# Mixture kernel: biases and expert weights in long rows, slot rows normalised by three engines and turned by halves

### Which function is being tuned?

```python
def mixture(x, slot_embeds, Wg, bg, Wu, bu, Wd, bd):
    x  = layernorm(x) * norm_g + norm_b
    se = (layernorm(slot_embeds) * slot_g + slot_b) * scale      # 1024 slots of 128
    logits   = einsum('nd,esd->nes', x, se)
    dispatch = softmax(logits, over tokens)
    combine  = softmax(logits, over all slots)
    slots = einsum('nd,nes->esd', x, dispatch)
    gate  = gelu(slots @ Wg + bg);  up = slots @ Wu + bu
    eout  = (gate * up) @ Wd + bd
    return einsum('ns,so->no', combine, eout)

x = x + 0.5 * mixture(layernorm(x), ...)
x = x + linear_attention(layernorm(x))
x = x + 0.5 * mixture(layernorm(x), ...)
x = x + 0.5 * ffn(layernorm(x)); x = x + favor_attention(layernorm(x)); x = x + 0.5 * ffn(layernorm(x))
```

### Which lines change?

The host lays out `bgu` and `bd` as two long rows (even and odd experts), and `wx` so that a pair of experts is one row of 6 KB on each partition. The biases are issued after the second pair. The gain and bias rows of the token norm leave `early` and get a load of their own. The first half's slot rows are normalised two by GpSimd and two by ScalarE, the second half's two by VectorE and two by ScalarE; all use the form x * r + shift. Four turned tiles fill one PSUM bank, which ScalarE evicts at once, 512 wide.

```diff
-SLOT_BANKS = ((2, 3), (6, 7))
+SLOT_BANK = (2, 3)
-DVE_ROWS = (3, 2)
+ROWS_BY = ("PPAA", "VVAA")
-WARM = {"start": 16, ...
+WARM = {"start": 14, ...
             for t in range(ST):
-                sp.dma_start(wx[:, 2 * t:2 * t + 2, :], ins["wx"].rearrange("e p w -> p e w")[:, 2 * t:2 * t + 2, :])\
-                    .then_inc(sem(f"ld_pair{t}"), 16)
-                if t == 0:
-                    for e in range(2):
-                        rows = slice(e * SLOTS, e * SLOTS + SLOTS)
-                        for dst, name in ((bgu_bc, "bgu"), (bd_bc, "bd")):
-                            sp.dma_start(dst[rows], ins[name].rearrange("(t e) o -> e t o", e=2)[e].partition_broadcast(SLOTS))\
+                sp.dma_start(wx[:, 2 * t:2 * t + 2, :].rearrange("p e w -> p (e w)"), ins["wx"][t]).then_inc(sem(f"ld_pair{t}"), 16)
+                if t == 1:
+                    for dst, name in ((bgu_bc, "bgu"), (bd_bc, "bd")):
+                        for e in range(2):
+                            rows = slice(e * SLOTS, e * SLOTS + SLOTS)
+                            sp.dma_start(dst[rows].rearrange("p t o -> p (t o)"), ins[name][e].partition_broadcast(SLOTS))\
                                 .then_inc(sem("ld_biases"), 16)
...
# GpSimd
-            for h in range(2):
+            def slot_deviation(h):
                 pool.wait_ge(sem("slot_var"), h + 1)
...
-                if h == 0:
-                    reciprocal_deviation("m0")
+            def slot_norms(h):
+                pool.wait_ge(sem("slot_shift"), h + 1)
+                for t in rows_of(h, "P"):
+                    pool.tensor_scalar(slot_rows[:, t, :], slot_rows[:, t, :], slot_r[:, 1, t:t + 1], slot_stat[:, t, 0:1], ALU.mult, ALU.add)\
+                        .then_inc(sem(f"slot_normP{h}"), 1)
+            slot_deviation(0)
+            reciprocal_deviation("m0")
+            slot_norms(0)
+            slot_deviation(1)
             affine_rows("m0")
...
# TensorE
-                        if k == 1:
+                        if k == 2:
                             turn_slot_rows(1)
-                        pe.wait_ge(sem(f"slot_t{k // 2}"), k % 2 + 1)
+                        pe.wait_ge(sem("slot_t"), k // 2 + 1)
...
# ScalarE
+                    act.dma_start(norm_rows[:], ins["norm_rows"]).then_inc(sem("ld_rows"), 16)
...
+                def slots_turned_out(h):
+                    act.wait_ge(sem("slot_turned"), h + 1)
+                    act.activation(slot_t[:, h * 512:h * 512 + 512], ps[:, SLOT_BANK[h], :], ACT.Identity,
+                                   bias=slot_col[:, 1:2], scale=slot_col[:, 0:1]).then_inc(sem("slot_t"), 1)
...
-                    last_rows(0)
+                    slot_norms(0)
                     tokens_out(0)
                     tokens_out(1)
-                    last_rows(1)
                     act.wait_ge(sem("slot_col"), 2)
-                    for k in range(2):
-                        act.wait_ge(sem("slot_turned"), SH + 2 * k + 2)
-                        act.activation(slot_t[:, 512 + k * SEQ:512 + k * SEQ + SEQ], ps[:, SLOT_BANKS[1][k], 0:SEQ], ACT.Identity,
-                                       bias=slot_col[:, 1:2], scale=slot_col[:, 0:1]).then_inc(sem("slot_t1"), 1)
+                    slots_turned_out(0)
+                    slot_norms(1)
+                    slots_turned_out(1)
...
# VectorE
                     slot_moments(0)
                     normalise(st)
+                    slot_shift(0)
+                    slot_columns()
+                    scaled(st)
                     slot_moments(1)
-                    slot_columns()
-                    slot_shift(0)
-                    scaled(st)
-                    slot_norms(0)
                     slot_shift(1)
-                    dve.wait_ge(sem("slot_col"), 2)
-                    for k in range(2):
-                        dve.wait_ge(sem("slot_turned"), 2 * k + 2)
-                        dve.tensor_scalar(slot_t[:, k * SEQ:k * SEQ + SEQ], ps[:, SLOT_BANKS[0][k], 0:SEQ], slot_col[:, 0:1], slot_col[:, 1:2],
-                                          ALU.mult, ALU.add).then_inc(sem("slot_t0"), 1)
                     slot_norms(1)
...
# host
+    pairs = lambda m: m.reshape(ST, 2, -1).transpose(1, 0, 2).reshape(2, -1)
+        "bgu": pairs(np.concatenate([a["L0_ffn_bg"], a["L0_ffn_bu"]], 1)),
+        "bd": pairs(a["L0_ffn_bd"]),
+        .reshape(ST, 2, P, EW).transpose(0, 2, 1, 3).reshape(ST, P, 2 * EW),
```

More of the change, by code:

```diff
@@ L52 @@
 MIXTURE_TILES = 13056
-SLOT_BANKS = ((2, 3), (6, 7))
+SLOT_BANK = (2, 3)
 DISP_BANK = (4, 5, 6, 4)
 SUM_BANK = (7, 5, 7, 5)
-DVE_ROWS = (3, 2)
+ROWS_BY = ("PPAA", "VVAA")
 CHECKS = (2, 3, 5, 6)
 LEAD = 4
-WARM = {"start": 16, "m0": 10, "la_features": 2, "la_kv": 2, "la_sums": 3, "la": 0, "m1": 10, "f0": 4, "fa_sums": 3, "fa": 8}
+WARM = {"start": 14, "m0": 10, "la_features": 2, "la_kv": 2, "la_sums": 3, "la": 0, "m1": 10, "f0": 4, "fa_sums": 3, "fa": 8}
 STAGES = ("m0", "la", "m1", "f0", "fa", "f1")
@@ L86, in columns @@
     return at
-N_EARLY = columns(EARLY, (("ident", P), ("norm_g", 1), ("norm_b", 1), ("slot_g", 1), ("slot_b", 1), ("scale", 1), ("norm_rows", 2 * D)))
+N_EARLY = columns(EARLY, (("ident", P), ("norm_g", 1), ("norm_b", 1), ("slot_g", 1), ("slot_b", 1), ("scale", 1)))
 N_LATE = columns(LATE, (("wqkv", 3 * D), ("wproj", D), ("headmask", D), ("bproj", D), ("bo", D), ("fw", 4 * D),
@@ L137, in build @@
         ident_r = sb("ident_r", [P, P], F32R)
+        norm_rows = sb("norm_rows", [P, 2 * D])
         half_power = sb("half_power", [P, ST // 2])
@@ L241, in build, with rows_of @@
         SH = ST // 2
+        def rows_of(h, engine):
+            return [h * SH + j for j in range(SH) if ROWS_BY[h][j] == engine]
         @block.sync
@@ L271, in affine_rows @@
             def affine_rows(st):
-                gain, bias = (early_col("norm_rows")[:, k * D:k * D + D].unsqueeze(1).broadcast_to([P, PER, D]) for k in range(2))
+                gain, bias = (norm_rows[:, k * D:k * D + D].unsqueeze(1).broadcast_to([P, PER, D]) for k in range(2))
                 if st == "m0":
-                    pool.wait_ge(sem("ld_early"), 16)
+                    pool.wait_ge(sem("ld_rows"), 16)
                 pool.wait_ge(*reached(f"{st}_z", PER))
@@ L330, in turn_slot_rows @@
             def turn_slot_rows(h):
[L332 to L337, removed]
+                for j in range(SH):
+                    who = ROWS_BY[h][j]
+                    pe.wait_ge(sem(f"slot_norm{who}{h}"), ROWS_BY[h][:j + 1].count(who))
+                    mm = turn(ps[:, SLOT_BANK[h], half(j)], slot_rows[:, h * SH + j, :])
+                mm.then_inc(sem("slot_turned"), 1)
             def moe_tensor(st):
@@ L674, in moe_scalar, with slot_norms @@
                     act.copy(ident_r[:], ident).then_inc(sem("ident_r"), 1)
-                def last_rows(h):
+                def slot_norms(h):
                     act.wait_ge(sem("slot_shift"), h + 1)
-                    for t in range(h * SH + DVE_ROWS[h], h * SH + SH):
+                    for t in rows_of(h, "A"):
                         act.activation(slot_rows[:, t, :], slot_rows[:, t, :], ACT.Identity, bias=slot_stat[:, t, 0:1], scale=slot_r[:, 1, t:t + 1])\
-                            .then_inc(sem(f"slot_last{h}"), 1)
+                            .then_inc(sem(f"slot_normA{h}"), 1)
+                def slots_turned_out(h):
+                    act.wait_ge(sem("slot_turned"), h + 1)
+                    act.activation(slot_t[:, h * 512:h * 512 + 512], ps[:, SLOT_BANK[h], :], ACT.Identity,
+                                   bias=slot_col[:, 1:2], scale=slot_col[:, 0:1]).then_inc(sem("slot_t"), 1)
                 def tokens_out(i):
@@ L855, in slot_norms @@
             def slot_norms(h):
[L857 to L860, removed]
+                dve.wait_ge(sem("slot_shift"), h + 1)
+                for t in rows_of(h, "V"):
+                    dve.tensor_scalar(slot_rows[:, t, :], slot_rows[:, t, :], slot_r[:, 1, t:t + 1], slot_stat[:, t, 0:1], ALU.mult, ALU.add)\
+                        .then_inc(sem(f"slot_normV{h}"), 1)
             def slot_shift(h):
                 dve.wait_ge(sem("slot_rstd"), h + 1)
-                cut = slice(h * SH + DVE_ROWS[h], h * SH + SH)
+                cut = slice(h * SH, h * SH + SH)
                 dve.scalar_tensor_tensor(slot_stat[:, cut, 0], slot_stat[:, cut, 0], -1.0, slot_r[:, 1, cut], ALU.mult, ALU.mult)\
@@ L1114, in arrange @@
     early = {"ident": np.eye(P, dtype=f), "norm_g": column(a["L0_ffn_norm_g"]), "norm_b": column(a["L0_ffn_norm_b"]),
-             "slot_g": column(a["L0_ffn_slot_g"]), "slot_b": column(a["L0_ffn_slot_b"]), "scale": np.broadcast_to(a["L0_ffn_scale"], (D, 1)),
-             "norm_rows": np.concatenate([repeat(a["L0_ffn_norm_g"]), repeat(a["L0_ffn_norm_b"])], 1)}
+             "slot_g": column(a["L0_ffn_slot_g"]), "slot_b": column(a["L0_ffn_slot_b"]), "scale": np.broadcast_to(a["L0_ffn_scale"], (D, 1))}
```

(8 more changed lines are left out.)

### What did one profiled run look like?

How to read it: one execution, slowest core, us unless ns; L and a number is a source line. 1 busy time by engine, 2 the same in 40 slices (tenths; PEclk the granted TensorE clock), 3 DMA queues, 4 the chain that set the end, 5 groups by cost and what they waited for, 6 DMA issues and landing times.

```text
span 157.9 us, 2301 instructions; the slowest of 8 cores (147.6 to 157.9 us)
## 1 busy us (share of the span) xinstructions
PE 139.8 (89%) x819; PEld 92.5 (59%) x819; DVE 85.1 (54%) x248; ACT 69.5 (44%) x170; POOL 15.4 (10%) x27
## 2 busy tenths in 40 slices
PE   6829996388799988869999999998999899989994
PEld 2217784012357745538862457756999457638993
DVE  0685680333265274568778578374541577576321
ACT  3033878211133503148575313505777254617860
POOL 0351000000001040370000000020000400020000
PEclk9975999855599999999888888888888888888888
DMA  4999999999999993000000000000000000000001
GB/s 120 198 201 168 209 190 224 401 289 309 347 378 308 353 339 156 0 0 0 0 4 0 0 0 0 6 0 4 4 0 0 0 0 6 0 4 4 0 0 33
DMA packets 6493, 16.80 MB, mean 106 GB/s; under 512 B 336, under 2 KB 3024, under 8 KB 6096
## 3 DMA queue, kind: packets, MB, share of 16 engines
q1 hardware_dynamic: 5776, 13.60, 31.8%
q0 software_dynamic: 144, 2.62, 4.9%
q10 hardware_dynamic: 560, 0.40, 1.0%
HBM read 16.49 MB, written 0.13 MB: 105 GB/s over the span
## 4 chain that ended last, share of the span: by engine, by line
PE 57%; DMA 13%; SPq 12%; DVE 7%; ACT 4%; POOL 2%; issue 2%; POOLq 0%; DVEq 0%
DMA wx<-in_wx 13%; PE ps L530 11%; PE ps L418 8%; PE ps L453 6%; PE ps L441 6%; PE ps L316 6%; SPq L249 6%; SPq L255 5%; PE ps L575 3%; PE ps L383 3%; PE ps L561 2%; ACT disp_t L654 2%; PE ps L522 1%; POOL rstd_f L269 1%; PE ps L525 1%
## 5 line engine op out<-in xcount | busy, mean ns | idle before, releaser
L418 PE MATMUL ps<-wx,slots_t 128*64 128x512 f32 x64 | 22.3, 792 | 6.0 <-DMA wx<-in_wx 6.0
L934 DVE SCALAR_TENSOR_TENSOR gate_up<-ps,rz_s,bgu_bc 128x512 f32<-128x512 f32 x16 | 12.0, 747 | 13.3 <-PE ps L418 9.4
L322 PE MATMUL ps<-zeros 128*128 128x512 bf16 x58 | 17.7, 456 | 1.2 <-DVE zeros L886 1.2
L725 ACT COPY hmid_t<-ps 128x256 f32<-128x256 f32 x16 | 6.0, 372 | 27.9 <-PE ps L316 27.9
L530 PE MATMUL ps<-act_hi,ffw_hi 128*128 128x256 f32 x64 | 13.2, 313 | 0.4 <-ACT act_hi L760 0.4
L418 PEld LDWEIGHTS ps<-wx,slots_t 128*64 128x64 f32 x64 | 4.1, 160 | 14.3 <-issue 14.0
L945 DVE TENSOR_TENSOR eout<-ps,bd_bc 128x128 f32<-128x128 f32 x16 | 4.7, 291 | 14.5 <-PE ps L441 14.4
L530 PE MATMUL ps<-act_lo,ffw_hi 128*128 128x256 f32 x64 | 12.4, 303 | 0.0
L453 PE MATMUL ps<-eout,comb 128*128 128x129 f32 x64 | 11.9, 315 | 0.0
L441 PEld LDWEIGHTS ps<-wx,hmid_t 128*64 128x64 f32 x128 | 8.2, 151 | 6.3 <-issue 4.3
L530 PEld LDWEIGHTS ps<-act_hi,ffw_hi 128*128 128x128 f32 x64 | 10.9, 219 | 1.0 <-ACT act_hi L760 0.8
(11 more groups left out here) (170 smaller groups left out, 234.0 us busy)
## 6 DMA issues: line engine op xcount, KB each, us to landing
wx<-in_wx SPq DMA_DIRECT2D x8, 768.0 KB, 19.1
ffw<-in_ffw SPq DMA_DIRECT2D x1, 2816.0 KB, 33.2
ffw_hi<-in_ffw POOLq DMA_DIRECT2D x1, 2560.0 KB, 15.6
bgu_bc<-in_bgu SPq DMA_DIRECT2D x2, 1024.0 KB, 17.3
late<-in_late SPq DMA_DIRECT2D x1, 1186.0 KB, 19.5
disp<-in_slot_embeds SPq DMA_DIRECT2D x2, 256.0 KB, 5.7
bd_bc<-in_bd SPq DMA_DIRECT2D x2, 256.0 KB, 18.8
early<-in_early ACTq DMA_DIRECT2D x1, 194.5 KB, 6.0
```

What stands on the lines that cost most here:

```text
L322: pe.matmul(ps[:, bank, :], zeros[:, 0:P], zeros[:], start=True, stop=True, skip_group_check=True)
L418: mm = pe.matmul(ps[e * SLOTS:e * SLOTS + SLOTS, 4 + t % 2, :], slots_t[:, t * P + e * SLOTS:t * P + e * SLOTS + SLOTS], wx[:, 2 * t + e, ...
L934: dve.scalar_tensor_tensor(gate_up[:, t % LEAD, :], ps[:, 4 + t % 2, :], rz_s[:, t:t + 1], bgu_bc[:, t, :], ALU.mult, ALU.add)\
```

### How long did it take before?

| | |
|---|---|
| device time, median of 3 runs | 150.0 us (149.23 to 150.51) |
| profiled execution, slowest core (core 4) | span 157.9 us |
| spans of the eight cores in it | 147.6 to 157.9 us |
| PE busy | 139.8 us, 89% |
| DVE / ACT / POOL busy | 85.1 / 69.5 / 15.4 us |
| moved by DMA | 16.80 MB, 6493 packets, 3024 of them under 2 KB |
| chain that ended last | PE 57%, DMA 13%, SyncE's queue 12%, DVE 7% |

### What was predicted before the run?

The prediction took late weight and bias transfers, with the clock falling while TensorE waits, to bound the first mixture, plus a late slot-row chain: 150.0 - 5 (loads) - 1.5 (slot rows) = 143.5 us, range 139.5 to 147.5.

### Faster or slower?

The kernel now needs 1.1% less time.

The kernel after takes 148.56 us (median of 16 executions, 146.78 to 155.35) against 150.06 us before; the ratio is 0.9886, 95% interval 0.9851 to 0.9921. So it is 1.1% faster, 1.5 us where 6.5 were forecast, and outside the range of 139.5 to 147.5. Executions in which one half of the chip ran at a lower clock are left out of the ratio.

A forecast was written before the change was run, and what follows sets the result against it.

The forecast's parts named there:

- Mostly short rows: Loads up to about 28 us: 120 to 224 GB/s with full DMA engines, put down to rows of 512 bytes and 2 KB.
- the loads give back 5 of 8.5 us: First mixture, experts' part: 30.8 us against 22.3 in the second; of these 8.5 us the new loads return 5.
- 10 MB at 300 GB/s: Loads before the last weight pair: some 33 us, pairs two to seven landing between about 20 and 36 us, mostly ahead of TensorE.
- The 1.5 us forecast: Slot rows: earlier shift, one 512-wide eviction and GpSimd doing two rows save 1.5 us for the logits and all behind.
- ScalarE's first row: Slot rows: it waits until 10.21 us for a shift queued behind the second half's moments; issued before them, ready at about 7.6 us.
- The named way to the other side: Biases slow from one row read 64 times: still about 13 us, landing later, time near 149 us; within 1% had chance 0.08.
- the slow case: Biases stay slow, holding back the first bias addition and pairs two to seven; near 149 us; within 1% had chance 0.08.

### Why was the prediction wrong?

**The cause.** The change gained 1.1% and not the 4.3% of the forecast because the broadcast biases, 2.6 MB, still move at 203 to 214 GB/s between two stretches at 296 to 370 GB/s. What holds them is that each of their transfers writes 64 of the 128 partitions. With each pair of half transfers joined into one of 128 partitions (and a DRAM row for every partition) the stretch rose to 326 to 340 GB/s and the kernel took 142.78 us; with the DRAM rows alone, still in halves, it stayed at 197 to 228 GB/s and 147.15 us. The Trainium skill states this in "SBUF — State Buffer", section "Door 1: The DMA port swizzle": partitions 0 to 63 reach only 8 of SBUF's 16 DMA ports, and it gives 196 GB/s for 64 partitions and 328 for 128. By that rule the trace agrees, with 203 to 214 and 326 to 340. A later section of that page, "Can I just issue two DMAs to hit both halves?", says that a second transfer on the other half hardly helps, since the two run one after the other; here the two halves made a single plateau.

**"Mostly short rows" as the reason for the slow stretch: the step that failed.** The prediction saw 120 to 224 GB/s up to 28 us beside rows of 512 bytes and 2 KB, and took the one for the cause of the other. Rate and row length changed together in that profile, and so did the number of partitions. With the short bias rows put back into the changed kernel it took 148.09 us, as with the long ones (148.56), and the stretch moved 195 to 215 GB/s with short rows, 203 to 221 with long ones. The Trainium skill, "DMA: Bandwidth & Descriptors", section "Specifications", sets the line rate from 512 bytes up. The trace agrees, since making the biases' main rows 16 KB in place of 2 KB left the rate where it was.

**The forecast that the loads give back 5 of 8.5 us.** The loss itself was sized rightly. The experts' part of the first mixture took 28.2 us on one core before, 19.7 us in the second mixture. The change brought it to 25.4 us, 2.7 us in place of 5. Joined transfers brought it to 19.6 us on the core that compares, so the 8.5 us were the loads' and what hung on them: on the core before, 4.6 us of waits, and nearly 4 us of longer products and turns while the clock was low. The prediction reckoned 10 MB at 300 GB/s; 2.6 MB of them go at 209, which is 12.4 us where 8.7 were counted, and every later pair comes that much later (one of the last products still waits 1.68 us for weights, at 38.88 us).

**The 1.5 us forecast for normalising and turning the slot rows earlier: wrong.** With the loads of the change and the old handling of the slot rows the kernel took 148.77 us, against 148.56 with the new one; with the joined loads 142.40 (old) against 142.78 (new). There are two reasons. One is that the chain begins earlier and does not end earlier. ScalarE's first row, put at 7.6 us by the forecast, did move, from a mean of 11.1 us over the cores to 7.7, but the first half's logits now run as eight products in a row while the granted clock is near half speed (0.53), and the second half is turned only behind them. Over the eight cores the first softmax exponential begins at a mean of 15.9 us in the kernel after, and at 15.0 with the same loads and the old slot part; with the joined loads at 15.9 and 15.3. The timeline of the kernel after, core 2:

```profile
7.98 0.87 ACT L693 ACTIVATE disp<-disp,slot_stat,slot_r 128x128 f32<-128x128 f32 x2
...
11.38 3.75 PE L371 MATMUL ps<-zt,slot_t 128*128 128x256 f32 x8 [1.03 <-ACT slot_t L698]
14.93 1.01 PE L329 MATMUL ps<-early,disp 128*128 128x128 f32 x4
15.98 0.78 ACT L698 ACTIVATE slot_t<-ps,slot_col 128x512 f32<-128x512 f32 x1 [3.54 <-PE ps L329]
16.66 0.47 ACT L666 ACTIVATE disp_t<-ps,negmax_s 128x256 f32<-128x256 f32 x1
16.81 1.99 PE L371 MATMUL ps<-zt,slot_t 128*128 128x256 f32 x8 [0.87 <-ACT slot_t L698]
```

ScalarE idles 3.54 us for the turned second half, and its exponentials, issued in order behind that eviction, wait with it. The other reason is that an earlier start would have met the biases: VectorE already waits 2.82 us for them with the first products done.

**The named way to the other side was close, for another cause.** The prediction put 149 us on biases that stay slow because one row is read 64 times. They did stay slow, and 148.56 us came of it, but the reading was not it: own rows for every partition left the rate unchanged. So that 149 us came near is luck, and so is that the change came out faster by just over 1%, as the prediction gave with a chance of 0.89. The prediction gave the slow case too little weight, though the page had the evidence: in the kernel before, core 4, 224 GB/s end and 401 begin where the biases end and the weights, on 128 partitions, take over. There VectorE's first bias addition starts, which had waited for the biases:

```profile
27.85 0.75 DVE L934 SCALAR_TENSOR_TENSOR gate_up<-ps,rz_s,bgu_bc 128x512 f32<-128x512 f32 x1 [3.80 <-DMA bd_bc<-in_bd]
```

**What gave the 1.5 us.** Longer bias rows and the slot part gave no gain that shows (148.09 us with the short rows, 148.77 with the old slot part). What is left is the second pair ahead of the biases, and the new layouts of the weights and of `early`. The trace shows two things. The experts' first products begin earlier, at a mean of 24.9 us over the cores of one execution against 26.0 before (24.2 with the loads of the change and the old slot part). And the clock falls less: on the two cores compared TensorE's first wait for weights went from 2.72 to 1.27 us, its idle time in sum from 4.6 to 5.7 us, and four products took 1.08 us in place of up to 1.98. Neither the order nor a layout was tried alone, so which of them did it is not shown.

### What carries over to other kernels?

Before laying rows out anew because a load is slow, ask which of row length, source and destination the slow stretch alone has, and compare it with a neighbouring stretch that differs in one of them. A load into 64 partitions went here at 203 to 214 GB/s and the same bytes into 128 partitions at 326 to 340, so join broadcast halves into one transfer, at the price of repeated rows in DRAM. Of a chain that is put in another order, look at where it ends and not only where it begins: here its first step came 2 us earlier, and the softmax behind it 0.6 to 0.9 us later than with the old order and the same loads.

### What did the runs show of the hardware?

One row broadcast to 128 partitions moved 321 to 367 GB/s on the eight cores while rows of 16 KB came (12 to 16 us), but near the end of the biases the rate fell, to 154 GB/s for 2 us on core 0; with a row for every partition the slices stayed at 319 GB/s or above from 7 us to the end of the loads. Into 64 partitions the source made no difference to the rate: 203 to 221 GB/s from one row, 197 to 228 from 64. TensorE's 128x512 products took 1.08 us for four on a core where the granted clock stayed at full speed through waits of up to 1.68 us, and up to 1.98 us on a core where, after a wait of 2.72 us, it fell to half.
